# A twelve-stage transformer kernel: layer norms folded into three cross attentions, a new layer norm, score products in fours, and maxima moved out of a batch's first step

## The chip, the cores and the metric

The kernel runs on one core of a Trainium2 chip. The metric is the device time of one execution in microseconds (us). Lower is better. PE is TensorE (PEld its weight loads), DVE is VectorE, ACT is ScalarE, POOL is GpSimd, SP is SyncE, which here only issues DMAs (SPq is its queue).

## What is computed

Twelve stages run one after another on a residual stream `x` of 32 sequences of 100 tokens and 128 features; four layers of self attention, cross attention and feed-forward. Each reads a layer norm of `x` and adds its result to `x`. The three cross attentions that matter here (stages s1x, s4x and s10x) attend from 100 queries to 1,444 context rows per sequence:

```python
def layernorm(x):                      # over the 128 features
    m = x.mean(-1, keepdims=True)
    return (x - m) / sqrt(((x - m) ** 2).mean(-1, keepdims=True) + 1e-5)
...
def xattn(queries, keys, values, mask, Wq, bq, Wk, bk, Wv, bv, Wo, bo):
    q, k, v = split_heads(queries @ Wq + bq), split_heads(keys @ Wk + bk), split_heads(values @ Wv + bv)
    scores = einsum('bhqd,bhkd->bhqk', q, k) / sqrt(HD)
    scores = where(mask, -1e15, scores)            # s4x only
    attn = softmax(scores, axis=-1)                # needs the row maximum
    return merge_heads(einsum('bhqk,bhkd->bhqd', attn, v)) @ Wo + bo
...
# s6a: self attention, 16 heads of 8 features, a linear bias by distance, causal
scores = einsum('bhqd,bhkd->bhqk', q, k) * scale + alibi_bias
```

s1x and s4x have 16 heads of 8 features, s10x has 8 heads of 16 (its norm has a gain and a shift).

## The kernel before

The stream stays in SBUF, features on the partitions, as `xT` [128, 3200]; the normalised copy is `xn`. Work on it goes by 8 groups of 400 columns (4 sequences). A `Stage` allocates memory and semaphores and ends with a barrier of all engines.

**`layer_norm` (line 83)** is a stage of its own, run 17 times. Per group g, PE forms the mean with a matmul (L117), DVE subtracts it (centring, L159), ACT squares (L145), PE adds the squares into rows of one PSUM bank (L126, two matmuls of 200 columns per group, 8 rows each). After all 8 groups, ACT takes one square root [128, 200] (L147), DVE one reciprocal (L162), and then PE spreads the result back per group (L135) and DVE multiplies (L165), in turn.

**`cross_attention` (line 477)** is one function with X, the number of row halves in use: X is 2 in s1x and s4x and 1 in s10x. Keys and queries are split into three bf16 terms each. For a sequence (batch) b, PE projects keys into a ring of three PSUM banks (units "K", L763), ACT reads them out, makes the head part (L868) and, after POOL's subtraction `krest` (L974), the middle part (L872); POOL makes the low part (L977). SP writes the parts to DRAM (`put_parts`, L647) and reads them back, stacked, into the buffer `kst` (`stack_keys`, L656, in four parts). Queries go the same way once per stage: `project_queries` (L738), splits on ACT and DVE, `put_queries` (L663), `stack_queries` (L668), `copy_queries` (L678). Two buffers `kst` alternate.

Softmax needs each row's maximum first. PE multiplies into a ring bank (unit "m", L756, three segments per pair of heads), DVE reduces it (L1037, in s4x L1034 with the mask). When all are in, DVE makes the shift (L1057 to L1067), unit "s" turns it (L772), ACT copies it, and a DMA puts it under the queries. Then come the true scores (L809), exponentials on ACT (L920) and products with the values (L827).

PE's order is written out. A batch has NE steps (24 with X = 2, 12 with X = 1), and `slots(t)` (line 514) says which ring units stand in each. A matmul into a ring bank waits until the unit three before it has been read:

```python
own = max_units(1, range(AHEAD, P))          # maxima of batch t+1
for g in range(TURN):
    out[g] += own[len(own) * g // TURN:len(own) * (g + 1) // TURN]
```

In s10x AHEAD is 2, P is 8 and TURN is 8: 18 own maxima stand in steps 0 to 7, the other 6 of a batch are made one batch earlier in steps 9 to 11, key projections "K" stand in steps 6, 7 and 8, the value projections "V" in 2, 4 and 5, "s" in 9. Scores stand behind a step's units in even steps and ahead of them in odd ones; products with values follow in odd steps. Units of the first batch come ahead of the loop, in the list `START`: three K units of sequence 0, V, K of sequence 1, then maxima. DVE clears buffers (10 memsets, L1085 to L1091) before it takes its part in the query split, and fills `kst0` (L1100, L1101) after it.

**`narrow_self_attention` (s6a, line 1424)** goes by units u of four heads, four per sequence: scores (L1505; unit u uses 32 rows of PE, those of its u mod 4), DVE adds the bias and takes the maxima (L1605, L1608), ACT does four exponentials (L1557), DVE inverts the sums (L1618), POOL multiplies (L1547), PE turns four tiles (L1512), and one product with the values per sequence (L1522). One projection ("fill", L1489 to L1495) goes with each sequence. PE issues the scores of two units in every second step, each of which waits until DVE has read unit u-4.

## Time and profile before

| | |
|---|---|
| median of 3 runs | 6624.7 us (6621.35 to 6634.77) |
| the profiled execution | 6630.79 us |
| its span | 6629.1 us, mean granted clock 0.954 |
| PE / PEld busy | 91% / 58% |
| DVE / ACT / POOL busy | 65% / 58% / 23% |
| DMA, q1 | 35.4% of 16 engines' span |

The profiled execution lies 6.1 us above the median. The stages follow one another with a barrier between, so a stage's change adds to the whole, whatever bounds the others. The shares above are averages over stages with different limits. In the rows, times are us from the span's start. A row of the timeline merges neighbours of a kind: its length reaches from the first to the last of them.

### The profile page before, as it was taken

Reading aid. Unit: us, or ns where it says so; the run is one execution under the profiler, and the core shown is the slowest. Engines: PE = TensorE matmul, PEld = TensorE weight load, DVE = VectorE, ACT = ScalarE, POOL = GpSimd, SP = SyncE. Lnnn points to the kernel's source line nnn. Section 1 sums busy time; section 2 is a strip of 40 time slices with the busy share of each in tenths; the row PEclk is TensorE's granted clock in tenths of the full one; section 3 lists DMA queues with packets and bytes.
Section 4 is the critical chain, followed back from the end, with each engine's and each line's share of the span. In section 5 each row is a group of like instructions: output and inputs, shape, how many; then the busy total and the mean of one; then the engine's idle time right before and its main releaser. Section 6 shows DMA issues by size and latency. Waiting matters only on the chain. (4 is left out here: it accounts for less than half of the span.)

```text
span 6629.1 us, 184907 instructions
## 1 busy us (share of the span) xinstructions
PE 6003.4 (91%) x74689; PEld 3825.1 (58%) x74689; DVE 4283.8 (65%) x10040; ACT 3830.2 (58%) x9376; POOL 1496.8 (23%) x1058
## 2 busy tenths in 40 slices
PE   7987999999999988999999999988878997899988
PEld 5654555555655654666666655555646555566664
DVE  6756888888455657777777634575345774666652
ACT  4763767776424654666666644485424774566652
POOL 1221111111101224334443200041011221222211
PEclk9997999999899997999999999878989999899998
DMA  0005556656110006555565311002522001878740
GB/s 27 1 1 164 163 163 174 169 157 169 45 60 14 2 27 184 158 156 158 162 170 159 97 50 37 17 2 79 186 76 75 2 2 51 247 242 243 236 144 14
DMA packets 293180, 709.13 MB, mean 107 GB/s; under 512 B 115354, under 2 KB 146728, under 8 KB 291712
## 3 DMA queue, kind: packets, MB, share of 16 engines
q1 hardware_dynamic: 289280, 689.13, 35.4%
q8 instruction: 581, 9.52, 0.6%
q0 software_dynamic: 3072, 8.46, 0.5%
q14 instruction: 247, 2.02, 0.1%
HBM read 438.82 MB, written 243.08 MB: 103 GB/s over the span
## 5 line engine op out<-in xcount | busy, mean ns | idle before, releaser
L1034 DVE CUSTOM_DVE_ANT_0 s4x_junk<-s4x_ps_ring,s4x_maskb 100x482 f32<-100x482 f32 (+1 forms) x1536 | 929.5, 656 | 274.8 <-PE s4x_ps_ring L756 241.4
L1037 DVE TENSOR_REDUCE s1x_seg_max<-s1x_ps_ring 100x1 f32<-100x482 f32 (+1 forms) x1536 | 909.4, 652 | 174.6 <-PE s1x_ps_ring L756 172.8
L920 ACT ACTIVATE s4x_p<-s4x_ps_sc 128x800 f32<-128x800 f32 x768 | 601.4, 836 | 122.5 <-PE s4x_ps_sc L809 121.4
L920 ACT ACTIVATE s1x_p<-s1x_ps_sc 128x800 f32<-128x800 f32 x768 | 599.0, 836 | 65.4 <-PE s1x_ps_sc L809 64.9
L1037 DVE TENSOR_REDUCE s10x_seg_max<-s10x_ps_ring 100x1 f32<-100x482 f32 (+1 forms) x768 | 460.7, 652 | 246.9 <-PE s10x_ps_ring L756 231.4
L756 PE MATMUL s1x_ps_ring<-s1x_kst,s1x_qmax 48*100 48x482 bf16 (+1 forms) x1536 | 413.4, 401 | 47.3 <-DVE s1x_seg_max L1037 20.7
L756 PE MATMUL s4x_ps_ring<-s4x_kst,s4x_qmax 48*100 48x482 bf16 (+1 forms) x1536 | 342.9, 395 | 21.5 <-DMA s4x_kst<-k_parts 18.0
L827 PE MATMUL s1x_ps_zps<-s1x_p,s1x_v 128*32 128x100 f32 x12288 | 346.4, 254 | 0.0
L827 PE MATMUL s4x_ps_zps<-s4x_p,s4x_v 128*32 128x100 f32 x12288 | 344.1, 252 | 0.3 <-issue 0.3
L920 ACT ACTIVATE s10x_p<-s10x_ps_sc 128x800 f32<-128x800 f32 x384 | 299.3, 835 | 50.7 <-PE s10x_ps_sc L809 50.3
L974 POOL TENSOR_TENSOR s1x_krest<-s1x_k 128x1444 f32<-128x1444 f32 x32 | 93.8, 2932 | 932.9 <-ACT s1x_k L868 932.9
L827 PEld LDWEIGHTS s1x_ps_zps<-s1x_p,s1x_v 128*32 128x32 f32 x12288 | 260.8, 110 | 73.2 <-issue 38.4
L827 PEld LDWEIGHTS s4x_ps_zps<-s4x_p,s4x_v 128*32 128x32 f32 x12288 | 258.8, 110 | 72.9 <-issue 64.9
L430 DVE TENSOR_TENSOR s5f_hid<-s5f_acted,s5f_wt 128x400 f32<-128x400 f32 x256 | 147.5, 576 | 230.2 <-ACT s5f_acted L342 227.1
L809 PEld LDWEIGHTS s4x_ps_sc<-s4x_qst,s4x_kst 51*128 51x128 bf16 x6144 | 231.5, 94 | 110.3 <-issue 1.3
L756 PE MATMUL s10x_ps_ring<-s10x_kst,s10x_qmax 96*100 96x482 bf16 (+1 forms) x768 | 231.8, 389 | 62.2 <-DMA s10x_kst<-k_parts 58.6
L809 PE MATMUL s4x_ps_sc<-s4x_qst,s4x_kst 51*128 51x100 bf16 x6144 | 277.6, 204 | 0.0
L801 PE MATMUL s4x_ps_sc<-s4x_maskbT,ident_bf 64*128 64x400 bf16 x1536 | 270.9, 334 | 0.0
L801 PE MATMUL s4x_ps_sc<-s4x_maskbS,s4x_swap 64*128 64x400 bf16 x1536 | 266.6, 329 | 0.0
L342 ACT ACTIVATE s5f_acted<-s5f_ps_gate,s5f_b 128x400 f32<-128x400 f32 x256 | 151.9, 594 | 196.6 <-PE s5f_ps_gate L272 196.6
L272 PE MATMUL s5f_ps_gate<-xn,s5f_w 128*128 128x400 f32 x576 | 243.6, 505 | 0.7 <-ACT s5f_hid L337 0.7
L297 PE MATMUL s5f_ps_out<-s5f_hid,s5f_w 128*128 128x400 f32 x576 | 242.5, 503 | 0.0
(667 smaller groups left out, 13676.3 us busy)
## 6 DMA issues: line engine op xcount, KB each, us to landing
k_parts<-s1x_k SPq DMA_DIRECT2D x192, 384.0 KB, 6.5
s1x_kst<-k_parts SPq DMA_DIRECT2D x256, 288.0 KB, 4.7
k_parts<-s4x_k SPq DMA_DIRECT2D x192, 384.0 KB, 6.7
s4x_kst<-k_parts SPq DMA_DIRECT2D x256, 288.0 KB, 4.7
k_parts<-s10x_k SPq DMA_DIRECT2D x192, 384.0 KB, 5.3
s10x_kst<-k_parts SPq DMA_DIRECT2D x128, 576.0 KB, 6.1
s7xa_ctx<-in_ctx SPq DMA_DIRECT2D x32, 768.0 KB, 4.2
s1x_ctx<-in_ctxT SPq DMA_DIRECT2D x32, 722.0 KB, 7.2
```

Of the source, the lines that this page charges most:

```text
L272: m = nc.tensor.matmul(gate_ps[j][:, 0:GT], w1_sb[:, e, parts[c]], x, start=True, stop=True)
L297: nc.tensor.matmul(out_ps[a % 2][:, 0:GT], w2_sb[:, e, c, :], hid[v % 3][:, :], start=start, stop=stop).then_inc(hid_used, 1)
L342: nc.scalar.activation(acted[j][:, :], gate_ps[j][:, 0:GT], ACT.Gelu_apprx_tanh, bias=b1_sb[:, u:u + 1]).then_inc(act_done, 1)
L430: nc.vector.tensor_tensor(hid[v % 3][:, :], src[:, :], wt[a % 2][:, e, :], ALU.mult).then_inc(hid_ready, 1)
L756: m = nc.tensor.matmul(bank[0:S, 0:w], qmax[bj][rows(x, RQ), pair, :], kst[bj][rows(x, RQ), pair, at:at + w], start=True, stop=True)
L801: nc.tensor.matmul(dst, pick[at, :], tile, start=(y == 0), stop=False, skip_group_check=True)
L809: m = nc.tensor.matmul(sc[g % 2][:, y, slot * S:(slot + 1) * S], kst[j][rows(x, RS), pair, c * KC:(c + 1) * KC], qst[j][rows(x, RS), pair, ...
L827: m = nc.tensor.matmul(zps[32 * n:32 * n + 32, quad * S:(quad + 1) * S], v1_all[j][:, at:at + 32], tile, start=(c == 0), stop=(c == NCH - 1))
L920: nc.scalar.activation(p[g % NP][:, :, :], sc[g % 2][:, :, 0:4 * S], ACT.Exp, scale=scale).then_inc(exp_done, 1)
L974: nc.gpsimd.tensor_tensor(krest[:, :], k[:, :], kpart[0][:, 0:S2], ALU.subtract).then_inc(k_used, 1)
L1034: nc.vector.tensor_tensor_reduce(junk[((3 * pair + sg) * X + x) % 2][:, 0:w], bank[0:S, 0:w], maskb[bj][:, at:at + w], 1.0, -3.0e38, ALU.a ...
L1037: nc.vector.tensor_reduce(top, bank[0:S, 0:w], AX.X, ALU.max).then_inc(ring_dve, 1)
```

## The change

1. **New norm, everywhere.** `norm_programs` replaces the body of `layer_norm`. The squares go into two banks (groups 0 to 4, and 5 to 7), 16 rows and 400 columns per group, so there are two square roots [128, 400] and eight reciprocals [128, 100] instead of one of each at 200 columns. DVE's order is written out below.
2. **Norms inside three cross attentions.** s1x, s4x and s10x call these programs inside their own stage. The three K units of sequence 0 are issued by PE between the norm's matmuls, ACT reads them right after the norm's last square root and makes the head part; the middle part follows after the norm. DVE's memsets go to POOL, ahead of its first `rest`. SP first issues the loads, then `put_parts(0)`, then the queries of group 0 alone, the stacking of keys and queries of sequence 0, and only then the other 7 groups' queries.
3. **s6a**: PE issues the scores of all four units of a sequence together, once DVE has read all four units before.
4. **s10x**: no own maxima in step 0; the 18 are spread over steps 1 to 7.
5. The start-up makes 8 copies for `pick` instead of 16 (L2725).

```diff
+def norm_programs(nc, G, st, src, dst, mean, var, gain=None, shift=None, given=None):
+    ROWS, SPLIT, QUARTER = 16, 5, GT // 4
...
+    def tensor(pe, middle=None):
...
+        for g in range(NG):
+            pe.wait_ge(squared, g + 1)
+            at = 128 - (g + 1) * ROWS
+            nc.tensor.matmul(var[part(g)][:, 0:GT], G["mean_band"][:, at:at + 128], square[g % 2][:, :], start=(g in (0, SPLIT)),
+                             stop=(g in (SPLIT - 1, NG - 1))).then_inc(var_ready, 1)
+            if g + 2 < NG:
+                mean_of(g + 2)
+            if g == 5 and middle:
+                middle()
+        pe.wait_ge(centred, NG)
+        for g in range(NG):
+            pe.wait_ge(inverted, 4 * (part(g) + 1))
+            if g >= 2:
+                pe.wait_ge(normed, g - 1)
+            nc.tensor.matmul(mean[g % 2][:, 0:GT], G["pick"][:, g, :], inverse[part(g)][:, :], start=True, stop=True).then_inc(spread, 1)
+
+    def scalar(act, middle=None):
...
+            nc.scalar.activation(square[g % 2][:, :], dst[:, columns(g)], ACT.Square).then_inc(squared, 1)
+            if g == SPLIT:
+                root(0)
+        root(1)
+        if middle:
+            middle()
+        if gain is not None:
...
+    def vector(dve):
...
+        for g in range(SPLIT + 1):
+            centre(g)
+        invert(0, 0)
+        centre(6)
+        invert(0, 1)
+        centre(7)
+        invert(0, 2)
+        invert(0, 3)
+        for g in range(4):
+            multiply(g)
+            invert(1, g)
+        for g in range(4, NG):
+            multiply(g)
...
 def cross_attention(...):
...
-            for g in range(TURN):
-                out[g] += own[len(own) * g // TURN:len(own) * (g + 1) // TURN]
+            skipped = 0 if X == 2 else 1
+            span = TURN - skipped
+            for g in range(span):
+                out[g + skipped] += own[len(own) * g // span:len(own) * (g + 1) // span]
...
-            put_queries(0)
-            put_queries(1)
-            for half in range(2):
-                sp.wait_ge(q_out[half], 96)
-            stack_queries(0, 0)
+            for landed, pairs in early:
+                for into, s in pairs:
+                    sp.dma_start(into, s).then_inc(landed, 16)
             sp.wait_ge(cleared, CLEARS)
             sp.wait_ge(filled, FILLS)
             put_parts(0, 0)
+            put_queries(0)
             for part in range(NPART):
                 stack_keys(0, 0, part)
+            sp.wait_ge(q_out[0], 96)
+            stack_queries(0, 0)
+            put_queries(1)
...
+            norm_scalar(act, first_keys)
+            mid(0, 0)
             query_head(0)
...
 def narrow_self_attention(...):
...
-                after(pe, t_ready, u - 3)
+                if g == 0:
+                    after(pe, t_ready, u)
...
-            for s in range(-5, STEPS + 3):
-                if s % 2 and s + 5 < STEPS:
-                    scores(s + 5)
-                    scores(s + 6)
+            for s in range(-4, STEPS + 3):
+                if s % 4 == 0 and s + 4 < STEPS:
+                    for g in range(4):
+                        scores(s + 4 + g)
```

How the instructions move, at three places. First PE at the start of s1x, before:

```order
L135 MATMUL s1ln_ps_back<-s1ln_inverse,pick 128x200 x16
...
L738 MATMUL s1x_ps_sc<-xn,s1x_wq 128x400 x8
L763 MATMUL s1x_ps_ring<-s1x_ctx,s1x_wk 128x482 x2
L763 MATMUL s1x_ps_ring<-s1x_ctx,s1x_wk 128x480
L768 MATMUL s1x_ps_ring<-s1x_wv,s1x_ctx 128x128 x11
```

and now:

```order
L103 MATMUL s1x_ps_sc<-xT,mean_mat 128x400
L808 MATMUL s1x_ps_ring<-s1x_ctx,s1x_wk 128x482 x2
L808 MATMUL s1x_ps_ring<-s1x_ctx,s1x_wk 128x480
L110 MATMUL s1x_ps_sc<-s1x_square,mean_band 128x400 x2
L121 MATMUL s1x_ps_sc<-s1x_inverse,pick 128x400 x8
L783 MATMUL s1x_ps_sc<-xn,s1x_wq 128x400 x8
L813 MATMUL s1x_ps_ring<-s1x_wv,s1x_ctx 128x128 x11
```

The key projection of sequence 0 (the two rows that write the ring from `wk`) moved from behind the query projection to ahead of the norm's last two variance matmuls.

Second, PE in s10x, from step 11 of a batch to step 3 of the next (the ring rows that read `kst` are the maxima, `ps_sc` the scores, `ps_zps` the products with the values), before:

```order
L756 MATMUL s10x_ps_ring<-s10x_kst,s10x_qmax 100x482 x2
L809 MATMUL s10x_ps_sc<-s10x_qst,s10x_kst 128x100 x16
L756 MATMUL s10x_ps_ring<-s10x_kst,s10x_qmax 100x480
L756 MATMUL s10x_ps_ring<-s10x_kst,s10x_qmax 100x482
L827 MATMUL s10x_ps_zps<-s10x_p,s10x_v 32x100 x16
L756 MATMUL s10x_ps_ring<-s10x_kst,s10x_qmax 100x482
L756 MATMUL s10x_ps_ring<-s10x_kst,s10x_qmax 100x480
L768 MATMUL s10x_ps_ring<-s10x_wv,s10x_ctx 128x128 x4
L809 MATMUL s10x_ps_sc<-s10x_qst,s10x_kst 128x100 x16
L756 MATMUL s10x_ps_ring<-s10x_kst,s10x_qmax 100x482 x2
L756 MATMUL s10x_ps_ring<-s10x_kst,s10x_qmax 100x480
L776 MATMUL s10x_ps_ring<-ident,s10x_zraw 100x128 x2
```

and now:

```order
L854 MATMUL s10x_ps_sc<-s10x_qst,s10x_kst 128x100 x16
L801 MATMUL s10x_ps_ring<-s10x_kst,s10x_qmax 100x482 x2
L872 MATMUL s10x_ps_zps<-s10x_p,s10x_v 32x100 x16
L801 MATMUL s10x_ps_ring<-s10x_kst,s10x_qmax 100x480
L801 MATMUL s10x_ps_ring<-s10x_kst,s10x_qmax 100x482 x2
L813 MATMUL s10x_ps_ring<-s10x_wv,s10x_ctx 128x128 x4
L854 MATMUL s10x_ps_sc<-s10x_qst,s10x_kst 128x100 x16
L801 MATMUL s10x_ps_ring<-s10x_kst,s10x_qmax 100x480
L801 MATMUL s10x_ps_ring<-s10x_kst,s10x_qmax 100x482
L821 MATMUL s10x_ps_ring<-ident,s10x_zraw 100x128 x2
```

The first row of each piece of before holds step 0's two maxima; they are gone, step 2 has three instead of two ahead of its value projection, step 3 two instead of three. Over a batch the own maxima go from 2, 2, 2, 3, 2, 2, 2, 3 (steps 0 to 7) to 0, 2, 3, 2, 3, 2, 3, 3.

Third, PE in s6a over half of a group of sequences (`ps_b` the scores, `ps_t` the turns), before:

```order
L1505 MATMUL s6a_ps_b<-s6a_kT,s6a_qT 100x400 x2
L1512 MATMUL s6a_ps_t<-ident,s6a_pr 100x100 x8
L1493 MATMUL s6a_ps_fill<-s6a_wv,xn 100x128 x4
L1505 MATMUL s6a_ps_b<-s6a_kT,s6a_qT 100x400 x2
L1512 MATMUL s6a_ps_t<-ident,s6a_pr 100x100 x8
L1522 MATMUL s6a_ps_z<-s6a_prT,s6a_v 32x100 x16
```

and now:

```order
L1568 MATMUL s6a_ps_t<-ident,s6a_pr 100x100 x4
L1561 MATMUL s6a_ps_b<-s6a_kT,s6a_qT 100x400 x4
L1568 MATMUL s6a_ps_t<-ident,s6a_pr 100x100 x4
L1548 MATMUL s6a_ps_fill<-s6a_wv,xn 100x128 x4
L1568 MATMUL s6a_ps_t<-ident,s6a_pr 100x100 x8
L1578 MATMUL s6a_ps_z<-s6a_prT,s6a_v 32x100 x16
```

Two pairs of score products per sequence became one run of four.

## Rows read from the trace of the kernel before

**Rows 1.** Timeline, s1x's norm, ACT, DVE, PE: start, length, engine, line, what [idle, releaser].
```profile
513.67 0.54 ACT L145 ACTIVATE s1ln_square<-xn 128x400 f32<-128x400 f32 x1 [0.81 <-DVE xn L159]
515.91 0.57 DVE L159 TENSOR_TENSOR xn<-xT,s1ln_ps_mean 128x400 f32<-128x400 f32 x1 [0.78 <-PE s1ln_ps_mean L117]
518.08 0.43 ACT L147 ACTIVATE s1ln_inverse<-s1ln_ps_var,eps 128x200 f32<-128x200 f32 x1 [1.03 <-PE s1ln_ps_var L126]
518.54 1.40 DVE L162 RECIPROCAL s1ln_inverse<-s1ln_inverse 128x200 f32<-128x200 f32 x1 [2.06 <-ACT s1ln_inverse L147]
520.00 6.45 PE L135 MATMUL s1ln_ps_back<-s1ln_inverse,pick 128*128 128x200 f32 x32 [1.95 <-DVE s1ln_inverse L162]
520.98 1.25 DVE L165 TENSOR_TENSOR xn<-xn,s1ln_ps_back 128x400 f32<-128x400 f32 x2 [1.04 <-PE s1ln_ps_back L135]
525.81 1.25 DVE L165 TENSOR_TENSOR xn<-xn,s1ln_ps_back 128x400 f32<-128x400 f32 x2 [0.36 <-PE s1ln_ps_back L135]
```

**Rows 2.** Timeline, s1x from the norm's first DMA to the first maximum; last row: DMA issues.
```profile
503.24 0.34 SPq L111 DMA_DIRECT2D s1x_wq<-in_L_xattn_Wqk  x1
538.64 10.23 SPq L663 DMA_DIRECT2D q_parts<-s1x_q  x12
542.18 1.47 ACT L885 ACTIVATE s1x_k<-s1x_ps_ring 128x482 f32<-128x482 f32 x3
549.62 2.91 POOL L977 TENSOR_TENSOR s1x_k<-s1x_krest,s1x_k 128x1444 bf16<-128x1444 f32 x1 [1.52 <-ACT s1x_k L872]
553.36 4.60 SPq L647 DMA_DIRECT2D k_parts<-s1x_k  x6
561.66 3.58 SPq L656 DMA_DIRECT2D s1x_kst<-k_parts  x8
567.46 1.01 PE L756 MATMUL s1x_ps_ring<-s1x_kst,s1x_qmax 48*100 48x482 bf16 x3 [17.55 <-DMA s1x_kst<-k_parts]
...
s1x_qmax<-q_parts SPq DMA_DIRECT2D x6, 75.0 KB, 7.0
```

**Rows 3.** Timeline, first DMA of the norm and first maximum, in s4x and s10x.
```profile
2446.22 0.33 SPq L111 DMA_DIRECT2D s4x_wq<-in_L_xattn_Wq  x1
2509.60 1.01 PE L756 MATMUL s4x_ps_ring<-s4x_kst,s4x_qmax 48*100 48x482 bf16 x3 [17.97 <-DMA s4x_kst<-k_parts]
5581.73 0.35 SPq L111 DMA_DIRECT2D s10x_wq<-in_L_x_wq  x1
5645.33 4.91 PE L756 MATMUL s10x_ps_ring<-s10x_kst,s10x_qmax 96*100 96x482 bf16 x9 [16.33 <-DMA s10x_kst<-k_parts]
```

**Rows 4.** Stretches of s6a: length, then PE, PEld, DVE, ACT, POOL busy, PEclk, DMA.
```profile
4290.50:4538.70 248.20, 222.58 (x1808) 129.98 (x1808) 186.53 (x444) 212.26 (x1051) 101.90 (x120) 0.74 0.01 2
4307.70:4316.80 9.10, 9.10 (x60) 5.07 (x62) 5.66 (x15) 7.18 (x36) 3.15 (x4) 0.50 0.00 0
4448.50:4455.40 6.90, 5.51 (x63) 3.05 (x61) 6.28 (x14) 6.90 (x37) 3.41 (x4) 1.00 0.01 2
```

**Rows 5.** Timeline, PE in s6a: four units' scores at once, two units' scores.
```profile
4272.06 1.47 PE L1505 MATMUL s6a_ps_b<-s6a_kT,s6a_qT 32*100 32x400 f32 x8
...
4464.88 1.66 PE L1505 MATMUL s6a_ps_b<-s6a_kT,s6a_qT 32*100 32x400 f32 x4
```

**Rows 6.** Waits of s10x, 5700 to 6350 us: us in total, times, longest.
```profile
PE s10x_ps_ring L756 <- DMA s10x_kst<-k_parts: 37.9, 26, 2.0
PE s10x_ps_ring L776 <- DVE s10x_seg_max L1037: 9.2, 27, 0.3
```

**Rows 7.** Timeline, PE in s10x: the last key projection and the first maximum behind "s".
```profile
5853.19 1.07 PE L763 MATMUL s10x_ps_ring<-s10x_ctx,s10x_wk 128*128 128x480 f32 x2
5856.40 0.58 PE L756 MATMUL s10x_ps_ring<-s10x_kst,s10x_qmax 96*100 96x482 bf16 x2 [1.38 <-DMA s10x_kst<-k_parts]
5879.82 0.58 PE L756 MATMUL s10x_ps_ring<-s10x_kst,s10x_qmax 96*100 96x482 bf16 x2 [0.96 <-DMA s10x_kst<-k_parts]
```

**Rows 8.** Timeline, DVE in the start-up.
```profile
8.09 4.15 DVE L2725 COPY pick<-ident 128x128 f32<-128x128 f32 x16
```

More of the change, by code:

```diff
@@ L102, in layer_norm @@
+        tensor, scalar, vector, _ = norm_programs(nc, G, st, src, dst, mean, var, gain, shift, given)
         block = st.ctx.enter_context(nc.Block())
-        def columns(g):
-            return slice(g * GT, (g + 1) * GT)
         @block.sync
@@ L131, in _ @@
-            pe.wait_ge(inverted, 1)
-            for g in range(NG):
-                after(pe, normed, g - 1)
-                for u in (2 * g, 2 * g + 1):
-                    m = nc.tensor.matmul(back[g % 2][:, u % 2 * HALF:(u % 2 + 1) * HALF], G["pick"][:, u, :], inverse[:, :],
-                                         start=True, stop=True)
-                m.then_inc(spread, 1)
+            tensor(pe)
         @block.scalar
         def _(act):
-            nc.scalar.activation(first[:, :], G["eps"][:, :], ACT.Sqrt)
@@ L142, in _ @@
[L142 to L153 removed]
+            scalar(act)
```

165 lines of the change are left out of this document (85 added, 80 removed).

## The prediction

> **What bounds the kernel now.** The stages run one after another, so I looked for each edit's place in the time, not at the average shares. I read first the timeline at the start of the three cross attentions, then the stretches and the timeline of s6a, then the waits and the timeline of s10x.
>
> At the start of s1x the reader should see a line of single steps with PE idle: the norm's first DMA leaves at 503.24, ACT begins to read the keys at 542.18, POOL ends the low part at 549.62 + 2.91 = 552.53, SP writes the parts from 553.36, reads them back from 561.66, and the first maximum starts at 567.46 after PE has waited 17.55 us for that DMA [rows 2]. That is 64.2 us from the norm's start. In s4x it is 63.4 us, in s10x 63.6 us [rows 3]. The keys depend on nothing that the norm computes, and yet stand behind it.
>
> In s6a a sequence takes 6.9 us at the full granted clock (2.4 GHz), with ACT busy 6.90 of 6.90, and 9.1 us at half clock (1.2 GHz), with PE busy 9.10 of 9.10 [rows 4]. So ACT bounds the one and PE the other. Over 31 sequences the mean is 248.20 / 31 = 8.0 us at a mean granted clock of 0.74.
>
> In s10x PE is held up once per batch by the stacked keys: 37.9 us in 26 waits, 1.46 us each [rows 6]. The key projection at 5853.19 belongs to the maximum at 5879.82, one batch later [rows 7]: a chain of 26.6 us through ACT, POOL, ACT, POOL and two DMAs, longer than the period of 5879.82 - 5856.40 = 23.4 us.
>
> **The norm outside the cross attentions (14 times).** Replay of s1x's norm with the new order. Square 5 ends at 513.67 + 0.54 = 514.2 [rows 1]; the first square root goes behind it. It has 400 columns where the row has 200 in 0.43, so I estimate 0.6, until 514.85. The reciprocal takes 1.40 for 200 columns [rows 1], about 0.73 for 100. DVE now does invert (to 515.6), centre 6 (0.57, to 516.2), invert (to 516.95), and centre 7 starts at 517.0 where it started at 515.91 [rows 1]: 1.1 us late, because DVE waits in front of its own order for a square root. Then the second half. Before, the root stood 2.2 us behind the last centring (518.08), and root, reciprocal and the first spread bring the first multiplication to 520.98. Now the first spread needs only the early root, so it stands right behind the last variance matmul: 517.0 + 2.1 = 519.1, and multiplication 0 at 520.0, 1.0 us early. But multiplications 0 to 3 alternate with reciprocals: 4 x (0.57 + 0.73 + 0.06) = 5.4 us, until 525.4. Number 4 follows at once; spread 5 may only start now and brings number 5 at 526.3 (0.9 behind its matmul; 520.98 - 520.00 for the pair in [rows 1]), and numbers 6 and 7 come at 527.0 and 527.8. The end is 528.4, before it was 525.81 + 1.25 = 527.06. So **+1.3 us each, +18 us in all**. In total DVE divides 800 columns where it divided 200. Bounds: +0.8 (roots and reciprocals a little cheaper than taken) to +2.0 (spread 5 and 6 wait longer), so +11 to +28.
>
> **The norm inside s1x, s4x and s10x.** T is the first DMA. The norm ends at about T + 26 (+1.3, and 0.7 because three key projections push the last variance matmuls back). The queries start a little later than before, but the keys no longer wait for them. Second root at T + 17; ACT reads the keys until T + 18.6. Before, from the start of this reading to the end of the low part it was 552.53 - 542.18 = 10.35 us [rows 2]; now it runs from T + 17.1, so the low part is ready at T + 27.6. In s10x the middle part stands behind eight scalings that follow the multiplications (to T + 27), so T + 31.2. The memsets, now on POOL, are 12 us of POOL's idle time from T and done before `rest`. SP writes the parts from T + 27.7; they are back in order after 561.66 - 553.36 = 8.3 us [rows 2], at T + 36. In between SP issues six small query DMAs; at the pace of 10.23 / 12 = 0.85 us [rows 2], they are covered but for a fraction. Then eight stackings (3.58 us), then the stacked queries, which land 7.0 us after issue [rows 2]: T + 36 + 3.6 + 7 = T + 46.8. That is now the last to arrive. s10x has 3.5 us more in front and fewer DMAs: T + 49. Gains: 64.2 - 47 = 17 in s1x, 16.5 in s4x, 14.5 in s10x. The other seven groups' queries (4.3 MB) now go out after this, and sequence 1's keys queue behind them on SP. In s1x and s4x 48 maxima cover that, in s10x only 24: there I take 1 us off. **Sum -47 us.** Bounds -30 (the small query DMAs slow the write-back, sequence 1 late) to -55.
>
> **s6a.** Four score products at once take 1.47 us, at half clock (by the shares of the clock at that time); two take 1.66 at half clock [rows 5]. So the rows of PE work side by side, and a sequence's scores fall from 3.3 to about 1.6 us: 1.7 us of PE per sequence at half clock, nothing where ACT is the bound. Mean clock 0.74 means about 52% of the time at half clock, 129 us or 14 sequences: -24 us if the clock stays as it is. The Trainium skill, page "TensorE: Matmul & The Clock Gate", section "HAM oscillation", says that idle gaps of PE bring the clock down; the change makes such gaps at full clock, where PE is busy 5.51 of 6.9 [rows 4] and loses another 0.9. If every sequence ran at half clock, each would take 9.1 - 1.7 = 7.4 us: (7.4 - 8.0) x 31 = -19 us. I take **-18 us**, near this, since PE loses part of its cover. Bounds: -34 (all at 6.9) to +5 (below).
>
> **s10x, step 0.** The work is only moved. What changes is where three maxima stand straight ahead of another kind of unit, which then waits for DVE's first reading: 9.2 / 27 = 0.34 us [rows 6]. Before this was in steps 3 and 7; now it is in 2, 4, 6 and 7, so +0.68 us between the maximum at 5856.40 and the next batch's last key projection. Both that stretch and the chain of 26.6 us close a loop over two batches, so a period grows by half, 0.34 us, and 31 of them by **+10 us**. Bounds: +21 (in full) to -8 (DVE's backlog behind step 11 gets two maxima shorter, and PE's products with values come earlier).
>
> **Start-up.** Eight of 16 copies of 4.15 us [rows 8]: **-2 us**.
>
> Sum: +18 - 47 - 18 + 10 - 2 = -39. Against the profiled execution that is 6630.8 - 39 = 6592; it stood 6.1 us over the median, so 6624.7 - 39 = **6586 us**. About 0.2% (13 us) is what a measurement of this kernel can tell from no change.
>
> **Rivals.**
> A, the forecast: 6586. Chance 0.62.
> B, the start-up gain is half: the stacking waits for the query path instead (the small query DMAs compete with the parts, then 4.3 MB of queries go ahead of sequence 1's keys). For it: SP's issue slowed to 1 us per DMA in the query write. Against: 48 maxima behind it. -23 instead of -47: 6610. Chance 0.13.
> C, the emptier step 0 helps: the true scores and exponentials of the new batch start earlier, everything behind too, and PE's wait for keys falls away, 1.46 x 31 = -45, without the +10: 6531. For it: DVE works without a pause from the wait on. Against: nobody waits for the scores there. Chance 0.12.
> D, s6a gets a new wait: the four products wait until DVE has read the fourth unit, and DVE then needs the first product at once. The product takes about 0.9 us at full clock and 1.7 at half; DVE has some 1.3 us of other work. If ACT feels it, +0.5 x 31 = +15 in place of -18: 6619, or 6604 if both cancel. Chance 0.08.
> E, slower. In s10x, the units behind three maxima wait not for one reading but for a backlog of three, 0.55 us each (nine maxima in 4.91 us, [rows 3]): 1.6 us at three new places, 4.9 us a batch, and the period takes it in full: 31 x 4.9 = +150, with the rest 6586 - 10 + 150 = 6726. It decides from 2.0 us per period (62 us against the -49 of the rest and 13 of the bound). Against it: the rows show 0.34 at such places. Chance 0.05.
>
> That the change does not do what it says is part of B: the K units may wait for their DMA inside the norm, and hold up its variances.
>
> **The numbers.** The range reaches from the lower bounds combined (about -70) to B and the better part of D: 6554 to 6616. C lies mostly below it, E above. Faster by over 0.2% (below 6611.5): A, C, half of B and of D: 0.84. Within 0.2%: 0.11. Slower: 0.05.
>
> **What would show it.** In the profile after: first maxima 47 us behind the first DMA in s1x and s4x, 49 in s10x; the low part at T + 27.6. A norm alone takes 25.1 us from its first DMA or matmul to the last multiplication, 1.3 more. In s6a the scores are four units in one row of about 1.6 us at half clock, and the 31 sequences take 230 us. In s10x the waits on DVE's reading stand four times per batch, and the wait for keys falls to about 1.1 us; the period grows by 0.3. I am wrong if s1x and s4x's batches in mid-stage change (their order is untouched), if the norm is not longer, or if s10x's period falls.

## The result, and the profile after

| | before | changed |
|---|---|---|
| median | 6623.02 us (6618.23 to 6634.77, 4 runs) | 6564.16 us (6557.56 to 6568.95, 4 runs) |
| the profiled execution | 6630.79 us, span 6629.1 | 6561.07 us, span 6559.1 |
| mean granted clock | 0.954 | 0.965 |

The changed kernel takes 0.9905 of the time before, 95% interval 0.989 to 0.9919, which is 63 us less (54 to 73). It is faster, by more than the forecast of 39 us, and inside the range. In the two profiled executions the stages account for 70 us. Each difference is taken from one stage's start to the next one's start, with the stage's own norm in it:

| start-up | s0 | s1x | s2f | s3a | s4x | s5f | s6a | s7 | s8 | s9 | s10s | s10x | s10f | s11 |
|---|---|---|---|---|---|---|---|---|---|---|---|---|---|---|
| -2.0 | -2.9 | -13.9 | +0.7 | -3.1 | -13.8 | -2.8 | -30.5 | -3.1 | -0.2 | +2.7 | -1.2 | +1.6 | -1.1 | -0.4 |

So in this pair s6a alone brings almost half, s1x and s4x most of the rest, and s10x nothing. It is one pair of executions, and a stage moves from profile to profile where its code does not: s1x is 6.8 us shorter in the run with s6a's edit alone, and in the run with the norm alone the loop of s6a is 8.0 us shorter and the 31 periods of s10x are 6.5 us longer.

**Start of s1x.** The changed kernel's timeline, in the columns of [rows 1], shows what answers to [rows 2]:

```profile
498.37 0.34 SPq L723 DMA_DIRECT2D s1x_wq<-in_L_xattn_Wqk  x1
515.78 1.49 ACT L936 ACTIVATE s1x_k<-s1x_ps_ring 128x482 f32<-128x482 f32 x3
523.29 2.93 POOL L1031 TENSOR_TENSOR s1x_k<-s1x_krest,s1x_k 128x1444 bf16<-128x1444 f32 x1 [1.52 <-ACT s1x_k L923]
526.32 4.28 SPq L688 DMA_DIRECT2D k_parts<-s1x_k  x6
530.65 3.90 SPq L704 DMA_DIRECT2D q_parts<-s1x_q  x6
534.59 3.71 SPq L697 DMA_DIRECT2D s1x_kst<-k_parts  x8
538.34 0.93 SPq L709 DMA_DIRECT2D s1x_qmax<-q_parts  x2
549.90 1.01 PE L801 MATMUL s1x_ps_ring<-s1x_kst,s1x_qmax 48*100 48x482 bf16 x3 [10.54 <-DMA s1x_qmax<-q_parts]
```

The low part of the keys ends at 526.22, T + 27.85 (T is the first DMA, 498.37), where 27.6 was forecast. The write of the parts and the stackings follow as forecast, one behind the other. Only the last step is off: the stacked queries are issued at 538.34 and the maximum starts at 549.90, 11.6 us later and not 7. (In s4x and s10x the low part was ready at T + 25.8 and T + 29.2, 1.8 and 2.0 us before its forecast, and the last step was as late.) The first maximum is at T + 51.5, in s4x at T + 49.6 and in s10x at T + 51.1.

**s6a.** The stretch of the 31 sequences in the changed kernel, in the columns of [rows 4], and under it two rows of PE's timeline:

```profile
4252.60:4473.50 220.90, 171.33 (x1860) 108.42 (x1852) 189.65 (x445) 211.76 (x1055) 103.73 (x122) 0.85 0.01 2
```

```profile
4386.16 0.93 PE L1561 MATMUL s6a_ps_b<-s6a_kT,s6a_qT 32*100 32x400 f32 x8 [0.61 <-DVE s6a_t L1661]
...
4392.20 1.67 PE L1561 MATMUL s6a_ps_b<-s6a_kT,s6a_qT 32*100 32x400 f32 x8 [0.61 <-DVE s6a_t L1661]
```

PE's work falls from 222.6 to 171.3 us, in part through the higher clock, and the loop from 248.2 to 220.9 us (251.7 to 220.9 between the first and the last copy of the products with values, which is meant by the loop from here on). ACT is busy for 211.8 of the 220.9 us: it bounds nearly the whole loop now. Four products take 0.93 us at full clock and 1.67 at half. The mean granted clock rises from 0.74 to 0.85.

**The norm.** DVE's timeline in the norm of s5f of the changed kernel, from the second-last centring to the third multiplication:

```profile
3779.14 0.51 DVE L148 TENSOR_TENSOR xn<-xT,s5ln_ps_mean 128x400 f32<-128x400 f32 x1
3779.57 0.77 DVE L153 RECIPROCAL s5ln_inverse<-s5ln_inverse 128x100 f32<-128x100 f32 x1
3780.25 0.51 DVE L148 TENSOR_TENSOR xn<-xT,s5ln_ps_mean 128x400 f32<-128x400 f32 x1
...
3783.17 0.57 DVE L157 TENSOR_TENSOR xn<-xn,s5ln_ps_mean 128x400 f32<-128x400 f32 x1 [1.09 <-PE s5ln_ps_mean L121]
3783.66 0.77 DVE L153 RECIPROCAL s5ln_inverse<-s5ln_inverse 128x100 f32<-128x100 f32 x1
3784.35 0.51 DVE L157 TENSOR_TENSOR xn<-xn,s5ln_ps_mean 128x400 f32<-128x400 f32 x1
3784.78 0.76 DVE L153 RECIPROCAL s5ln_inverse<-s5ln_inverse 128x100 f32<-128x100 f32 x1
3785.46 0.51 DVE L157 TENSOR_TENSOR xn<-xn,s5ln_ps_mean 128x400 f32<-128x400 f32 x1
```

Compare starts, not lengths. A reciprocal of 0.77 us is followed by a multiplication 0.68 to 0.69 later, and a multiplication of 0.51 by a reciprocal 0.43 later: of two instructions with nothing to wait for, the second starts some 0.09 us before the first one's end. A pair takes 1.11 us where the forecast had 0.57 + 0.73 + 0.06 = 1.36.

**s10x.** PE's waits in the changed kernel from 5630 to 6280 us, in the columns of [rows 6]:

```profile
PE s10x_ps_ring L813 <- DVE s10x_seg_max L1104: 18.1, 53, 0.3
PE s10x_ps_ring L808 <- DVE s10x_seg_max L1104: 18.1, 53, 0.3
PE s10x_ps_ring L801 <- DMA s10x_kst<-k_parts: 14.3, 20, 1.4
```

Two kinds of unit, two times a batch each: the four waits of 0.34 us per batch stand where the forecast put them. The wait for the stacked keys falls from 37.9 to 14.3 us.

### The profile page after: what moved, and what is told of

The parts are those of the page before. It is cut to its first block and busy times, and to the rows that moved or that the text cites. A ratio compares the mean times of both kernels' runs of the same rounds, so it can differ in the third digit from the quotient of the medians.

```text
span 6559.1 us, 183996 instructions
## 1 busy us (share of the span) xinstructions
PE 5942.9 (91%) x74145; PEld 3691.3 (56%) x74145; DVE 4317.6 (66%) x10115; ACT 3838.1 (59%) x9393; POOL 1529.0 (23%) x1094
```

## The experiments

Each kernel's ratio is to the kernel before, measured beside it on the same chip. The medians of the kernel before there were 6633.3, 6635.5, 6631.6 and 6635.4 us in the four sets. Ratios are safer than microseconds between sets.

### One part of the change alone

**s6a alone.** The kernel before, with the diff's edit of s6a:

```diff
-                after(pe, t_ready, u - 3)
+                if g == 0:
+                    after(pe, t_ready, u)
...
-            for s in range(-5, STEPS + 3):
-                if s % 2 and s + 5 < STEPS:
-                    scores(s + 5)
-                    scores(s + 6)
+            for s in range(-4, STEPS + 3):
+                if s % 4 == 0 and s + 4 < STEPS:
+                    for g in range(4):
+                        scores(s + 4 + g)
```

> The kernel before with the edit of s6a alone. Theory (read from the profile after): s6a itself is worth about -30 us, since ACT ends up as the bound of nearly every sequence (mean sequence about 7.1 us, loop about 221 us in place of 251) and nothing outside s6a moves: ratio 0.9954, 6593 us against 6623. Rival (the sum of the prediction): -18 us, ratio 0.9973, and the rest of the 30 us in the profile comes from a clock that stood better by chance or through other stages: then the loop here takes about 233 us.

Measured: 6610.29 us, ratio 0.9963 (0.9946 to 0.998), -25 us (-36 to -13). In its profile the loop of s6a takes 219.5 us. The stretch, in the columns of [rows 4]:

```profile
4284.50:4504.00 219.50, 170.30 (x1848) 107.86 (x1844) 190.31 (x447) 212.38 (x1060) 104.19 (x122) 0.85 0.01 2
```

The loop takes 219.5 us here and 219.5 to 227.1 in ten profiles with this edit in all. Without it, it takes 251.7 in the kernel before and again in the next run, but 243.7 in the run with the norm alone, where s6a's code is also that of the kernel before:

```profile
4281.50:4525.20 243.70, 213.43 (x1848) 124.64 (x1848) 186.95 (x445) 213.18 (x1052) 103.09 (x121) 0.79 0.01 2
```

There the granted clock was 0.79 and not 0.74. So the edit is worth 17 to 32 us by the pair that is compared, 26 between the means (249.0 and 223.1), and part of the 31 in the first pair is a clock that stood low in the kernel before. The -25 us by the ratio agrees; its interval would allow 18 as well.

**The slots of s10x alone.** The kernel before, with the maxima of the own batch over steps 1 to 7:

```diff
-            for g in range(TURN):
-                out[g] += own[len(own) * g // TURN:len(own) * (g + 1) // TURN]
+            skipped = 0 if X == 2 else 1
+            span = TURN - skipped
+            for g in range(span):
+                out[g + skipped] += own[len(own) * g // span:len(own) * (g + 1) // span]
```

> The kernel before with the maxima of the third cross attention's own batch spread over steps 1 to 7 alone. Theory: the period of s10x grows by 0.34 us per batch, +10 us in 31, so 6633 us, ratio 1.0015, and PE's wait for the stacked keys falls from 37.9 us to about 14 without any gain from it. Rival C: the emptier first step helps, -45 us, ratio 0.993. Rival: it only moves waiting about, 0.

Measured: 6634.97 us, ratio 1.0001 (0.999 to 1.0011), between -7 and +7 us. PE's wait for the stacked keys falls to 9.5 us. So rival C (-45 us) is out, and the forecast +10 is outside the interval too, though not by much.

**The norm alone.** The kernel before, with the new order in all 17 norms, each still in front of its stage (and 8 instead of 16 copies in the start-up):

```diff
 def layer_norm(nc, name, G, src, dst, gain=None, shift=None, loads=(), given=None):
     with Stage(nc, name) as st:
+        mean, var = ([st.ps(f"{n}{j}", [128, BANK]) for j in range(2)] for n in ("mean", "var"))
+        tensor, scalar, vector, _ = norm_programs(nc, G, st, src, dst, mean, var, gain, shift, given)
```

> The kernel before with the new order of the norm in all 17 norms, each still a stage of its own. Theory (read from the profile after): DVE takes a pair of multiplication and quarter reciprocal every 1.11 us, not every 1.36, so each norm ends 0.6 us earlier: -10 us in 17, with -2 us from the shorter start-up 6611 us, ratio 0.998. Rival (the sum of the prediction): +1.3 us each, +22 us in 17, 6643 us, ratio 1.003.

Measured: 6617.87 us, ratio 0.9969 (0.9957 to 0.9982), -21 us (-29 to -12). The sign is the theory's and the rival falls. From the sixth centring to the end of the last multiplication, every one of the 17 norms in this run takes 14.24 us. In the kernel before, 7 of 17 take 14.00 us and 10 take 15.42. The sum is 242.1 against 252.1 us. With the start-up that is 12 us, as the theory said, and inside the interval. The profiled execution gained 16: these 12, and 8 in the loop of s6a at a better clock, where the code is untouched, less 6.5 in the periods of s10x, where it is untouched too. Two views of the kernel before in the norm of s7 show what the 1.4 us are: PE's timeline, and two stretches in the columns of [rows 4]:

```profile
4563.76 7.86 PE L135 MATMUL s7ln_ps_back<-s7ln_inverse,pick 128*128 128x200 f32 x32 [1.96 <-DVE s7ln_inverse L162]
```

```profile
4549.00:4562.00 13.00, 11.84 (x48) 7.68 (x47) 4.57 (x8) 5.72 (x11) 0.00 (x0) 1.00 0.01 2
...
4563.70:4567.00 3.30, 3.24 (x10) 3.24 (x11) 0.74 (x3) 0.00 (x0) 0.00 (x0) 0.54 0.00 0
```

PE stood idle for 1.96 us behind the last variance, as in [rows 1] and in all 17, and then ran the first spreads at a granted clock of 0.54: 7.86 us where [rows 1] has 6.45. The clock lies below full speed at this place in all 10 of the longer norms and in none of the 7. The new norm has a gap of 0.68 us there, and no lower clock in any of the 17. The whole norm of s7 in the changed kernel, 4480.6 to 4502.3 us, has a granted clock of 1.00:

```profile
4480.60:4502.30 21.70, 18.64 (x48) 7.73 (x47) 13.47 (x24) 6.62 (x12) 0.00 (x0) 1.00 0.00 1
```

Against a norm of the good kind, the new order costs 0.24 us (14.24 - 14.00), not 1.3; against the other kind, it gains 1.2.

**Without the new slots.** The changed kernel, with the loop over `range(TURN)` back in its place (the diff above reversed).

> The changed kernel with the old spread of the maxima in s10x (all eight steps). Theory: 31 batches of 0.34 us come back, -10 us against the changed kernel: 6554 us, ratio to before 0.9895, period of s10x 24.1 us, PE's wait for the keys 1.2 us per batch or more. Rival: the fused start-up makes the first batches later and the wait for keys grows, so that the old spread is worth nothing or costs something: 6564 us or more.

Measured: 6563.52 us, ratio 0.9888 (0.9872 to 0.9905). The gain of 10 us is not there in the medians (6563.5 and 6564.2). By the ratios it might be (0.9888 against 0.9905, with intervals that overlap). The batches tell why. Between the copies of the sums of 32 batches of s10x, the 31 periods sum up to 727.1, 728.1, 733.6 and 739.0 us in the four profiles with the old slots (before, s6a alone, norm alone, this one), and to 737.8, 734.3, 738.0, 736.5, 738.8 and 734.1 in six with the new (the changed kernel, slots alone, and four runs below). With the old slots, a period in mid-stage varies from 23.2 to 27.5 us with the moment at which the stacked keys arrive. With the new ones, 14 of the 31 periods of the changed kernel and 17 of the run with the slots alone lie between 24.21 and 24.23 us. The edit puts its own waits on PE's path and takes the variation away. The means are 732.0 and 736.6 us, so the two come out about even, with the old slots ahead by less than they vary.

### Why the three starts gained 37 us and not 47

No run has the norms inside the three cross attentions alone. The ratios of s6a, the slots and the norm alone leave 18 us for them (63 less 25, 0 and 21), with a scatter of about as much; the 37 us are read from the first copies of the sums in the traces of before and after. The edits that follow change SP's order in all three, and were made to the changed kernel. The first, A:

```diff
             stack_queries(0, 0)
-            put_queries(1)
...
             for part in early_parts:
                 stack_keys(1, 1, part)
+            put_queries(1)
             if masked:
```

A moves the write of the other seven groups' queries behind sequence 1's keys.

> The changed kernel with the write of the other seven groups' queries (six DMAs) moved on SP from directly behind the stacked queries to behind sequence 1's parts and keys, in all three cross attentions. Theory: this write shares the 16 DMA engines with the stacked queries of sequence 0, which now land 11.5 us after issue where they took 7.0 before; moved, they land after 7.0 to 8, the first maximum of s1x comes at T + 47 to 48 and not 51.5, and three stages give 3.5 to 4.5 us each: -10 to -13 us against the changed kernel, 6552 us. Rival: the stacked queries wait only for the stacked keys ahead of them (eight DMAs) and the write comes behind both: first maximum at T + 51 as now, 6564 us.

Measured: 6566.15 us, ratio 0.99 (0.9882 to 0.9918). First maxima at T + 50.8, T + 50.5 and T + 50.0: the rival. The write of the seven groups was not what delayed the stacked queries. (Alone it did harm in s4x: the first copy of sums came at T + 146.0 there, 4 to 7 us later than in any other changed kernel.)

B moves the stacked queries ahead of all but the first part of the stacked keys:

```diff
-            for part in range(NPART):
-                stack_keys(0, 0, part)
+            stack_keys(0, 0, 0)
             sp.wait_ge(q_out[0], 96)
             stack_queries(0, 0)
+            for part in range(1, NPART):
+                stack_keys(0, 0, part)
             put_queries(1)
```

> The changed kernel where SP, in all three cross attentions, issues the stacked queries of sequence 0 behind the first of the four (s1x, s4x: two DMAs of eight) parts of the stacked keys and not behind all of them. Theory: the queries' DMA lands late because it stands in the DMA engines behind 1.5 MB of keys, of which the first maxima need only the first quarter. First maximum of s1x at T + 44 to 46 (now 51.5), some 6 us earlier in each of three stages, as long as the later parts come before their maxima: -12 to -20 us against the changed kernel, 6544 to 6552 us. Rival: the small query DMA is slow of itself (short rows), lands some 10 us after its issue wherever it stands, and only the wait for the written queries moves: first maximum at T + 49 or later, -5 us or nothing, 6559 to 6566.

Measured: 6558.62 us, ratio 0.9893 (0.9872 to 0.9915). SP's and PE's timeline at the start of s1x:

```profile
534.97 0.83 SPq L709 DMA_DIRECT2D s1x_qmax<-q_parts  x2
535.84 2.84 SPq L697 DMA_DIRECT2D s1x_kst<-k_parts  x6
538.73 3.18 SPq L704 DMA_DIRECT2D q_parts<-s1x_q  x6
...
548.14 9.07 SPq L688 DMA_DIRECT2D k_parts<-s1x_k  x6
```

```profile
539.77 0.58 PE L802 MATMUL s1x_ps_ring<-s1x_kst,s1x_qmax 48*100 48x482 bf16 x3 [1.38 <-DMA s1x_qmax<-q_parts]
```

Issued at 534.97, the queries are there at 539.77, 4.8 us later and not 11.6. The first maxima come at T + 42.2, T + 40.5 and T + 45.1, 6 to 9 us earlier. So their lateness was the keys in front of them (eight stackings of 288 KB, 2.3 MB and not the theory's 1.5). The Trainium skill, page "DMA: Bandwidth & Descriptors", section "Queues, rings and completion order", says that each DMA engine takes a ring's descriptors in order; the two runs agree: what was issued in front of the queries cost them 6.8 us, what was issued behind them nothing that could be seen. The trace of the kernel before had it already. Its DMA issues at 552 to 553.3, 566 to 568 and 608 to 611 us, the stacked queries of sequences 0, 1 and 2 of s1x (KB each, median us to landing):

```profile
s1x_qmax<-q_parts SPq DMA_DIRECT2D x2, 75.0 KB, 2.2
...
s1x_qmax<-q_parts SPq DMA_DIRECT2D x2, 75.0 KB, 11.4
...
s1x_qmax<-q_parts SPq DMA_DIRECT2D x2, 75.0 KB, 7.0
```

Sequence 0's were issued there ahead of all keys, and landed in 2.2 us; sequence 1's were issued right behind the eight stackings, as sequence 0's are now, and landed in 11.4. The 7.0 of [rows 2] is the median of these six.

But of the gain in first maxima the time shows little. The first copy of sums, at the end of batch 0, comes 5 us earlier in s1x (T + 127.4, the changed kernel T + 132.5) and at the same time in s10x (107.1 and 107.4). In s4x it comes at T + 140.9. The changed kernel has 138.8 there, but five other profiles with the same order in s4x have 141.4 to 142.4, so B gives 1 us there or nothing, and 138.8 is the exception. In s1x the six writes of sequence 1's parts take 9.07 us to issue behind the bulk of the queries, where the changed kernel took 6.2.

Both together, A and B:

> The changed kernel with the stacked queries of sequence 0 behind the first part of the stacked keys and, with it, the write of the other seven groups' queries behind sequence 1's parts and keys. Theory (read from the run with the first of these alone: the first maximum of s1x came 8 us earlier, but the six writes of sequence 1's parts took 9 us to issue where they took 6, and in s4x the maxima of sequence 1 then waited 11.7 us for its keys, behind the write of the seven groups): the first results come 5 to 8 us earlier in s1x and s4x, where now only s1x's did, by 5: 8 to 16 us less than the changed kernel, 6548 to 6556 us. Rival: the first maxima of sequence 1 wait for its keys whatever the order of the writes, as sequence 1's chain through the parts begins no earlier: 6558 to 6564 us, as with the first alone.

Measured: 6558.56 us, ratio 0.9882 (0.9864 to 0.9899). The first copy of sums in s1x is at T + 124.4, 8 us earlier, as the theory had it. In s4x it is at T + 141.6: nothing. PE's, SP's and POOL's timelines in s4x say what is late next there:

```profile
2479.11 3.01 SPq L704 DMA_DIRECT2D q_parts<-s4x_q  x6
2482.16 0.43 SPq L673 DMA_DIRECT2D s4x_mask<-in_mask  x1
...
2497.77 3.85 POOL L1039 TENSOR_SCALAR s4x_maskb<-s4x_mask 100x1444 bf16<-100x1444 uint8 x1 [23.32 <-DMA s4x_mask<-in_mask]
2501.71 2.92 POOL L1029 TENSOR_TENSOR s4x_krest<-s4x_k 128x1444 f32<-128x1444 f32 x1
2504.65 1.41 ACT L924 ACTIVATE s4x_k<-s4x_krest 128x1444 bf16<-128x1444 f32 x1 [25.23 <-POOL s4x_krest L1029]
2505.97 0.23 ACT L949 ACTIVATE s4x_shiftT<-s4x_ps_ring 48x100 bf16<-48x100 bf16 x1
...
2506.25 1.04 PE L802 MATMUL s4x_ps_ring<-s4x_kst,s4x_qmax 48*100 48x482 bf16 x3 [12.37 <-ACT s4x_shiftT L949]
```

In s4x, the one stage with a mask, POOL waits for sequence 1's mask, whose load SP issues behind the bulk of the queries; the third sequence's keys stand behind it on POOL, ACT's middle part of them behind POOL, the shifts behind that on ACT, and PE's next maximum waits 12.37 us for the shifts. The changed kernel has the same chain (POOL gets the mask at 2503.89, the shifts come at 2512.11), but there the maxima come so late that PE waits for the shifts only 0.22 us. That maximum starts at T + 87.4 in the changed kernel and at T + 88.4 here: what A and B gained in front of it was lost in this wait. So the mask's chain bounds s4x's start only once the queries are early. This is read from the traces. A run with the mask's load further forward was not made.

### s10x: what the waits are worth

Two edits of the order in s10x. The first, C, puts the unit of another kind behind the first maximum of its step. It was made to the changed kernel, and to the one with the old slots:

```diff
             out[AT["O"]].append((("O",), "dve"))
+        if X == 1:
+            for g in range(TURN):
+                maxima = [u for u in out[g] if u[0][0] == "m"]
+                others = [u for u in out[g] if u[0][0] != "m"]
+                out[g] = maxima[:1] + others + maxima[1:]
         return out
```

C on the new slots:

> The changed kernel where in the third cross attention the unit of another kind stands behind the first maximum of its step, not behind all two or three. Theory: PE bounds s10x, and the four waits of 0.34 us per batch on DVE's reading lie on its path; they go, and the period falls from the floor of 24.21 us by up to 1.36 us, until PE's wait for the stacked keys comes back for a part: between 23.2 and 23.9 us, -10 to -30 us in 31 batches, 6534 to 6554 us. Rival: the floor of 24.2 is set by the chain of the keys (projection, parts, two DMAs), which does not get shorter: the waits move to the stacked keys and the time stays at 6564.

Measured: 6557.55 us, ratio 0.9887 (0.987 to 0.9903). PE's waits, and the stretch from 5632 to 6282 us in the columns of [rows 4]:

```profile
PE s10x_ps_ring L806 <- DMA s10x_kst<-k_parts: 52.4, 26, 3.3
PE s10x_ps_ring L806 <- ACT s10x_v L948: 9.6, 27, 0.4
```

```profile
5632.00:6282.00 650.00, 588.00 (x9264) 418.36 (x9257) 437.91 (x876) 426.40 (x636) 158.33 (x54) 0.97 0.78 237
```

The four waits of 0.34 us are gone (one on ACT's reading has come), and the wait for the stacked keys has grown from 14.3 to 52.4 us. The periods sum up to 738.9 us, no less than the 737.8 of the changed kernel. Batch 0 ends 4 us earlier (T + 103.5 in place of 107.4), and the stage as a whole takes 2.9 us less; what else the median gained lies within the scatter. So the rival was the nearer: the waits moved. And they moved to a worse place. The longest is now 3.3 us, the granted clock of the stretch 0.97 (1.00 in the changed kernel), and some periods take 26.

C on the old slots:

> The changed kernel with the old spread over eight steps and with the unit of another kind behind the first maximum of its step in the third cross attention. Theory (the stacked keys bound the old spread, with waits up to 2.6 us that vary from batch to batch): the two waits of 0.34 us go, and the wait for the keys grows by as much; period and time stay as in the run with the old spread, 24 us and 6564. Rival (PE's own work bounds it): 0.68 us per batch less, -21 us, 6543 us.

Measured: 6572.31 us, ratio 0.9898 (0.9879 to 0.9917). The wait for the keys is 52.0 us with a longest of 4.0, the clock 0.95, and the periods sum up to 747.1 us, the most of all. The rival (-21 us) is out by the periods; the interval of the ratio only just reaches it. The theory had it right that the waits only move. Fewer of them in front made the time no better, and in the profile 8 us worse than with the same slots unmixed; that this is the clock's part is likely and was not shown by itself.

The second, D, made to C on the new slots, moves the key projections and the high and the middle part one step forward:

```diff
-         {"Z": 3, "z": 4, "O": 5, "s": TURN + 1, "V": (2, 4, 5), "K": (6, 7, 8), "head": 9, "mid": 11}
+         {"Z": 3, "z": 4, "O": 5, "s": TURN + 1, "V": (2, 4, 5), "K": (5, 6, 7), "head": 8, "mid": 10}
```

> The run with the unit of another kind behind the first maximum of its step, and with the three key projections, the high and the middle part of the keys one step earlier (steps 5, 6, 7, then 8 and 10, in place of 6, 7, 8, 9 and 11) in the third cross attention. Theory: with the waits of 0.34 us gone, s10x is bound by the chain of the stacked keys (2.0 us per batch of PE's waiting), and the long ones of these waits bring TensorE's clock to its half level for a while; a chain that starts a step (2 us) earlier takes away most of both: PE's wait for keys under 0.6 us per batch, the granted clock 0.99 or more, the period 22.5 to 23.3 us, -25 to -45 us against the changed kernel, 6520 to 6540 us. Rival: SP's order binds it, not the projection (the writes of the parts stand behind the late stackings and the copy of the queries of the step before): the wait stays at 1.5 us or more and the time at 6550 to 6564.

Measured: 6575.99 us, ratio 0.9915 (0.9889 to 0.9941). PE's waits from 5632 to 6282 us:

```profile
PE s10x_ps_sc L859 <- ACT s10x_p L976: 34.3, 26, 1.4
PE s10x_ps_ring L822 <- DVE s10x_spart L1139: 20.6, 26, 0.8
PE s10x_ps_ring L806 <- ACT s10x_v L948: 9.5, 26, 0.4
...
PE s10x_ps_ring L806 <- DMA s10x_kst<-k_parts: 4.4, 3, 3.3
```

Here the first half of the theory came true (the wait for keys is 0.17 us a batch, the clock 0.99) and the time did not follow: the period is 24.68 us nearly throughout. ACT now does the high and the middle part in steps 8 and 10, and PE waits for the exponentials (1.3 us a batch) and for the shifts (0.8). Neither theory had this. Three loops of s10x (the keys, DVE's readings, ACT's exponentials) lie within 1.5 us of one another: in mid-stage, the shortest periods that recur are 23.2 us with the old slots, 24.2 with the new and 24.7 here. So taking away one wait uncovers the next.

### s6a: four side by side, or all in one step?

Made to the changed kernel:

```diff
                 if s % 4 == 0 and s + 4 < STEPS:
-                    for g in range(4):
-                        scores(s + 4 + g)
+                    scores(s + 4)
+                    scores(s + 5)
                 if 0 < s <= STEPS:
                     turn(s - 1)
+                if s % 4 == 0 and s + 4 < STEPS:
+                    scores(s + 6)
+                    scores(s + 7)
```

> The changed kernel where in s6a the four score products of a sequence are issued as two and two, with the transposes of the unit before between them. Theory (the gain comes from four products that run side by side on TensorE): a sequence gets back up to 1.7 us of PE at half clock, the loop of 31 takes 240 to 250 us where it now takes 221, the granted clock is at half level for 100 us or more and not 65: 6584 to 6594 us. Rival (the gain comes from issuing them all in the first step, one step later than the old first pair): the loop stays at 221 to 226 us, 6564 to 6569.

Measured: 6609.88 us, ratio 0.9966 (0.9952 to 0.998), some 40 us slower than the changed kernel. The stretch of the loop, in the columns of [rows 4], and two rows of PE's timeline:

```profile
4263.00:4530.00 267.00, 235.70 (x1852) 135.83 (x1850) 190.94 (x447) 214.89 (x1053) 103.96 (x122) 0.72 0.01 1
```

```profile
4381.91 0.92 PE L1561 MATMUL s6a_ps_b<-s6a_kT,s6a_qT 32*100 32x400 f32 x4
...
4397.36 1.66 PE L1561 MATMUL s6a_ps_b<-s6a_kT,s6a_qT 32*100 32x400 f32 x4
```

Two products take 0.92 us at full clock and 1.66 at half, four take 0.93 and 1.67. So the second pair is free when it is issued straight behind the first. With the pairs apart the loop takes 266.5 us, 15 more than in the profile of the kernel before, at a granted clock of 0.72. What differs from before is the one wait for all four units and the later moment of issue, so these are likely a loss of their own, which the four side by side pay for with the rest; the lower clock may have a part in it.

### Together

A and B with C, made to the changed kernel (the diffs above):

> The same, and the unit of another kind behind the first maximum of its step in the third cross attention. Theory: the two act in different places, so the 3 to 7 us that the second gave alone (6557.6 against 6564) come on top: 6543 to 6552 us, less than every kernel run so far. Rival: the second was worth nothing but the scatter of its runs: no less than the run beside it.

Measured: 6548.63 us (6542.91 to 6563.31, 4 runs), ratio 0.9867 (0.9849 to 0.9885). This is the lowest of all, and its interval lies just under that of the changed kernel (0.989 to 0.9919), but the two come from different chips, it overlaps with that of the run beside it (0.9864 to 0.9899), and its own profiled execution is its slowest. The medians say 16 us less than the changed kernel, the ratios 25, and the profiled executions nothing; what C adds to A and B is within the scatter.

## Why the prediction was right, and where it was off

The sign and the range held. The forecast was 24 us too high against the ratio (-39, measured -63), and 31 against the two profiles (-70). Point by point:

- **Norms, +18 us forecast: wrong in sign.** The norms got shorter, 0.6 us each in the 17 of the run with the norm alone. Two steps failed. DVE's instructions were added up by length where only starts count (1.11 us a pair, not 1.36; centring 7 was 0.6 us late, not 1.1). And the replay stood on one norm, s1x's, which is of the kind that keeps its clock; I wrote of what the new order does to DVE and not of the PE gap of 1.95 us in [rows 1], which in 10 of 17 norms cost 1.4 us through TensorE's clock. The forecast's sign of failure ("if the norm is not longer") was the right one to watch.
- **Start of the cross attentions, -47 us forecast: right mechanism, over-sized.** In s1x everything up to the stackings came within 0.3 us. The step that failed is the last: "which land 7.0 us after issue". The 7.0 is the median of three sequences whose times are 2.2, 11.4 and 7.0; behind eight fresh stackings, where the change puts the queries, it is 11. The first maxima came 12.7, 13.8 and 12.5 us earlier, where 17, 16.5 and 14.5 were forecast. The first copies of sums came 12.7, 15.8 and 8.5 us earlier, together 37, of which some 3 are the early 138.8 in s4x.
- **s6a, -18 us forecast, -30.5 measured: under-sized.** The price per sequence was right (1.7 us of PE at half clock forecast; two rows of 1.66 against one of 1.67 make 1.65), though the row of 1.47 us that it was read from lies only in part at half clock (0.61 on average). What failed is the step "I take -18, near this, since PE loses part of its cover", which put nearly every sequence at half clock. With a clock as before, it would have been the -24 that stands beside it, and the means over all profiles, 249.0 and 223.1 us, are 26 apart. In this pair TensorE was at half clock for (1 - 0.85) / 0.5 = 30% of the loop, 66 us, where it had been for 52%, 129 us. By the forecast's own prices, 66 us of sequences at 7.4 and the rest at 6.9 make 218.5 us, near the 220.9. The rule of the Trainium skill, page "TensorE: Matmul & The Clock Gate", section "HAM oscillation", that idle gaps bring the clock down, was carried too far here: the trace has PE busy for 78% of the loop where it was 90%, and the clock higher. Where PE waits longer at a time the traces agree with it: in the norm of s7 the clock fell with a gap of 1.96 us, and in s10x it is lower in the runs that wait most for the keys. What many short gaps do no run here shows, and why s6a's clock stood higher stays open.
- **s10x, +10 us forecast.** The waits stand where forecast, 0.34 us each, and the wait for keys fell to 0.5 us a batch (forecast 1.1). The profiles of before and after agree with the sum (periods +10.7 us), but that is luck: the profile of the kernel before has the shortest of four sums with the old slots, the means differ by 4.6 us, and the run with this part alone gives 0 +/- 7. The step "a period grows by half of 0.68" took a fixed loop; in fact the shortest period grew from 23.2 to 24.2, and what varied above it went.
- **Start-up, -2 us:** -2.0.
- **Rivals.** B's sign (a new wait of the start-up) was there in part, through the keys in front of the queries and not through the small query DMAs or the bulk. C, D and E did not occur: DVE's backlog of E would show as waits over 0.34 us, and there is none.
- What was to stay did: a period of s1x and s4x in mid-stage is 35.02 and 39.41 us (35.04 and 39.42 before).

The errors by the profiles, against the forecast: the stages outside s6a and the cross attentions, with their norms, -29 us; s6a -13; the cross attentions +11. Together they are the 31. That the time lies in the range owes something to luck: without the +11, the other two would come to -42 by the profiles, and the range went 32 us below the forecast.

## What to carry to other kernels

Price an edit from the starts of neighbouring instructions, and replay it on every instance of a stage, not on one: the norm whose row I read was of the faster of two kinds. Compare more than one profile before an edit gets the credit for a stage: the unedited loop of s6a took 251.7 us twice and 243.7 once. The time to landing of a small DMA is mostly that of what was issued in front of it (2.2 us with nothing there, 11.4 behind eight stackings); read it at the place that the edit gives it and not from a median, but see what comes next before you hurry it, as most of the 6 to 9 us won here were lost again. Where several loops lie within a few per cent, as in s10x, a wait taken away comes back under another name, and an idle gap of PE can cost more than its length.

## What the runs showed of the hardware

- Four fp32 score products of 32 rows by 400 columns, issued one behind the other with nothing between, take 0.93 us at full clock and 1.67 at half; two take 0.92 and 1.66.
- Two DVE instructions with nothing to wait for overlap by some 0.09 us (0.77 long, the next start 0.68 later).
- 1.96 us without work on TensorE were, in 10 of 17 norms, followed by a stretch at half clock (0.54 over 3.3 us in s7); in the other 7 the same gap was not.
- Small DMAs (75 KB) landed 2.2 us after issue with nothing in front, 4.3 behind two stackings of 288 KB, and 11 behind eight.
- In s10x the granted clock over 650 us was lower where PE waited more for the stacked keys: 1.00 in the six profiles with 9 to 14 us of such waits in all, 0.98 to 0.99 in the four with 30 to 38, and 0.95 to 0.98 in the three with 52 to 53. (D, with 4 us of these but 55 of two other kinds, has 0.99.) The longest single wait says less: 2.7 us stands beside 1.00 in one profile and 2.4 beside 0.98 in another.
